# Where expert weights and quantised weights are loaded and prepared in a fused six-layer kernel

### What does this kernel compute?

```python
x = x + _L0_xattn_ref(_layernorm(x), ctx_1024, Wq, Wk, Wv, Wo)      # 16 heads of 64 over 256 context rows
x = x + _L0_attn_ref(_layernorm(x), ...)                             # rotary attention, 16 heads of 16
x = x + _L0_ffn_ref(_layernorm(x), norm1_w, w1, act_scale, act_bias, norm2_w, w2)
x = x + _L1_xattn_ref(ctx_1024, ctx_1024, _layernorm(x), mask, Wv, Wk, Wq, Wo, bo)
x = x + _L1_attn_ref(_layernorm(x), ...)                             # attention with alibi bias
x = x + _L1_ffn_ref(_layernorm(x), gate_w, bias, W1, W3, W2, sw1, sw3, sw2)

# in _L0_ffn_ref, for w1 and w2 (1024 x 256 and 256 x 1024):
def weight_quant(w):
    scale = 1.0 / jnp.clip(jnp.mean(jnp.abs(w)), EPS_Q, None)
    return jnp.clip(jnp.round(w * scale), -1, 1) / scale

# in _L1_xattn_ref, Wv, Wk, Wq are 16 x 16, the same for every head:
q = jnp.einsum('nlhd,ed->nlhe', q, Wq)

# in _L1_ffn_ref: 32 experts, 4 chosen per token, 256 places per expert
h = jax.nn.silu(jnp.einsum('ecd,edi->eci', xe, W1)) * jnp.einsum('ecd,edi->eci', xe, W3)
ye = jnp.einsum('eci,eid->ecd', h, W2)
yrows = ye[eid, posc] * gflat[:, None]
```

### What was edited?

- The weights of each expert are packed on the host into one block of 128 rows of 1,536 bytes, and loaded by one DMA (before: three, with rows of 256, 256 and 512 bytes). Each of the 32 experts has a place of its own in buffers that are free by then: 15 are loaded after the last tile's first layer, 17 after its third. Nothing is loaded for weights among the experts.
- Expert rows are read as two neighbouring table rows per partition (`(p k)` for `(k p)`).
- The per-head matrices come as one host-built block-diagonal array, in place of 24 small DMAs behind a memset.
- The quantised layer's raw weights are loaded behind those of the first stage, into four other buffers, and are summed and rounded by VectorE in pieces between tile 0's attention units (before: all at once, ahead of the copies to `qk`, whose buffer they shared).
- In tile 0 the odd units' scores go to a second PSUM bank, and may start one exponential earlier.
- 64 small multiplications stand at TensorE's beginning, and six `warm` fillings of the run-out grow, by 32 multiplications of 512 columns in all.

```diff
-0:warm.9 1:d_xt   0:warm.16 2:m_out   0:warm.12 1:m_out   0:warm.10 0:c_xt   0:warm.16 0:c_tr   0:warm.13 0:m_out
+0:warm.16 1:d_xt  0:warm.22 2:m_out   0:warm.16 1:m_out   0:warm.13 0:c_xt   0:warm.19 0:c_tr   0:warm.22 0:m_out
...
-        diag = setup.cut(3, P)
-        diag_loads = [(diag[HD * h:HD * h + HD, n, HD * h:HD * h + HD], a["L1_xattn_W" + k])
-                      for n, k in enumerate("qkv") for h in range(P // HD)]
+        diag = const_for_setup([3, P], a["L1_xattn_Wqkv"])
...
-        raw_loads.append((up_raw, chunked(a["L0_ffn_w1T"])))
-        raw_loads.append((down_raw, chunked(a["L0_ffn_w2T"])))
+        up_raw = [prD[:].rearrange("p u k n -> p (u k n)"), prTD[:].rearrange("p u s k n -> p (u s k n)")]
+        down_raw = [prB[:].rearrange("p g c n -> p (g c n)"), prTC[:].rearrange("p g c n -> p (g c n)")]
+        for half in range(2):
+            raw_loads.append((up_raw[half], a["L0_ffn_w1T"][half * P:(half + 1) * P, :]))
+            raw_loads.append((down_raw[half].rearrange("p (c n) -> p c n", n=D),
+                              chunked(a["L0_ffn_w2T"][half * (FF // 2):(half + 1) * (FF // 2), :])))
...
+        free_early = [(raw[:, raw_rest.at:], raw.shape[1] - raw_rest.at), (cx[:].rearrange("p u k d -> p (u k d)"), 4 * KC * D),
+                      (flat2(wo), PAIRS * D)]
+        free_late = [(flat2(wqkv_b), DC * 3 * D), (sq[:], FF), (hid[:], FF), (hq[:].bitcast(F32), FF // 2),
+                     (prB[:].rearrange("p g c n -> p (g c n)"), FF), (down_w[:].rearrange("p c n -> p (c n)").bitcast(F32), FF),
+                     (flat2(wo_b), DC * D), (norm2[:], FF), (qkB[:], 2 * D)]
+        EARLY = len(places(free_early))
+        ex_w = (places(free_early) + places(free_late))[:E]
...
+        def scores_bank(t, u):
+            return psB[:, 0, :] if t.c == 0 and u % 2 else psS[:]
...
             load_x(Tile(0))
-            for dst, src in raw_loads:
-                sp.dma_start(dst, src).then_inc(s_raw, 16)
             for dst, src in first:
                 sp.dma_start(dst, src).then_inc(s_first, 16)
             load_context(Tile(0))
+            for dst, src in raw_loads:
+                sp.dma_start(dst, src).then_inc(s_raw, 16)
             for dst, src in once:
                 sp.dma_start(dst, src).then_inc(s_once, 16)
-            sp.wait_ge(s_setup_pool, 2)
-            for dst, src in diag_loads:
-                sp.dma_start(dst, src).then_inc(s_diag, 16)
...
             def load_weights(e):
-                p = e.par
-                if e.back(2).exists:
-                    sp.wait_ge(ex_weights.sem, ex_weights.at(e.back(2), 0))
-                sp.dma_start(ex_w13[:, p, :, 0:EI], a["L1_ffn_W1"][bass.ts(e.c, D), :].rearrange("(c p) n -> p c n", p=P)
-                             ).then_inc(ex_w_in[p], 16)
-                sp.dma_start(ex_w13[:, p, :, EI:], a["L1_ffn_W3"][bass.ts(e.c, D), :].rearrange("(c p) n -> p c n", p=P)
-                             ).then_inc(ex_w_in[p], 16)
-                sp.dma_start(ex_w2[:, p], a["L1_ffn_W2"][bass.ts(e.c, EI), :]).then_inc(ex_w_in[p], 16)
+                sp.dma_start(ex_w[e.c], a["expert_weights"][bass.ts(e.c, P), :]).then_inc(ex_w_in[e.c >= EARLY], 16)
...
                 if t.c == TILES + 1:
                     sp.wait_ge(tail.sem, tail.at(Tile(TILES - 1), "x1"))
-                    load_weights(Tile(0))
-                    load_weights(Tile(1))
+                    for n in range(EARLY):
+                        load_weights(Tile(n))
+                if t.c == TILES + 2:
+                    sp.wait_ge(ffn.sem, ffn.at(Tile(TILES - 1), "added"))
+                    for n in range(EARLY, E):
+                        load_weights(Tile(n))
...
-                sp.dma_start(ex_x[n], expert_in[bass.ts(e.c, CAP), :].rearrange("(k p) d -> p k d", p=P)
+                sp.dma_start(ex_x[n], expert_in[bass.ts(e.c, CAP), :].rearrange("(p k) d -> p k d", p=P)
...
-            load_rows(Tile(0))
-            load_rows(Tile(1))
-            for c in range(2, E):
+            for c in range(E):
                 load_rows(Tile(c))
-                load_weights(Tile(c))
...
+            for _ in range(64):
+                mm(psB[:, 0, 0:P], onesb[:], onesb[:], True, True)
...
-                if u >= 1:
-                    pe.wait_ge(exp_done.sem, exp_done.at(t, u - 1))
+                if u >= 2 or (u and t.c):
+                    pe.wait_ge(exp_done.sem, exp_done.at(t, u - 1 if t.c else u - 2))
...
             def a_qp(t, c, g):
-                if t.c == 0 and (c, g) == (0, 0):
-                    act.wait_ge(s_setup_dve, 11)
...
             def a_s(t, u):
                 dve.wait_ge(scores_ps.sem, scores_ps.at(t, u))
...
+                if t.c == 0 and u < 2:
+                    sum_weights(u)
+                if t.c == 0 and u == 3:
+                    weight_scales()
+                if t.c == 0 and u >= 4:
+                    quantise_weights(u - 4)
```

More of the change, by code:

```diff
@@ L160 @@
     0:a_tr.6 1:f_up 2:d_av.2 0:a_z.6 2:d_s.3 3:m_xt 0:a_tr.7 0:a_v.0 0:a_z.7 3:m_gu 0:a_v.1 0:a_y 2:d_tr.6
-    2:d_tr.7 2:d_av.3 1:f_ht 2:d_r 1:f_down 3:m_out 2:d_o 0:warm.7 0:b_xt 0:b_qkv 0:warm.9 1:d_xt 2:c_xt 1:d_g
+    2:d_tr.7 2:d_av.3 1:f_ht 2:d_r 1:f_down 3:m_out 2:d_o 0:warm.7 0:b_xt 0:b_qkv 0:warm.16 1:d_xt 2:c_xt 1:d_g
     2:c_qkv 1:d_s.0 0:b_qkt 0:warm.5 0:b_s 1:d_tr.0 2:c_s 1:d_tr.1 1:d_av.0 0:b_tr 1:d_s.1 0:b_av 1:d_tr.2
     0:b_aot 0:b_wo 1:d_tr.3 0:warm.4 2:c_tr 1:d_av.1 1:d_s.2 2:c_av 1:d_tr.4 2:c_aot 1:d_tr.5 2:c_wo 1:d_av.2
-    1:d_s.3 2:m_xt 2:m_gu 0:f_xt 0:f_up 0:warm.16 2:m_out 1:d_tr.6 1:d_tr.7 1:d_av.3 1:d_r 0:warm.4 1:d_o
+    1:d_s.3 2:m_xt 2:m_gu 0:f_xt 0:f_up 0:warm.22 2:m_out 1:d_tr.6 1:d_tr.7 1:d_av.3 1:d_r 0:warm.4 1:d_o
     0:warm.7 0:f_ht 0:warm.3 1:c_xt 0:f_down 1:c_qkv 0:warm.3 0:d_xt 0:d_g 1:c_s 0:d_s.0 0:d_s.1 0:warm.4
     0:d_tr.0 0:d_tr.1 0:warm.4 1:c_tr 0:d_av.0 1:c_av 0:d_s.2 0:d_tr.2 1:c_aot 0:d_tr.3 1:c_wo 0:d_av.1 0:d_s.3
-    0:d_tr.4 1:m_xt 1:m_gu 0:d_tr.5 0:d_av.2 0:warm.4 0:d_tr.6 0:warm.12 1:m_out 0:d_tr.7 0:d_av.3 0:d_r
-    0:warm.4 0:d_o 0:warm.10 0:c_xt 0:c_qkv 0:warm.8 0:c_s 0:warm.16 0:c_tr 0:warm.2 0:c_av 0:warm.4 0:c_aot
-    0:c_wo 0:warm.9 0:m_xt 0:m_gu 0:warm.13 0:m_out 0:warm.45
+    0:d_tr.4 1:m_xt 1:m_gu 0:d_tr.5 0:d_av.2 0:warm.4 0:d_tr.6 0:warm.16 1:m_out 0:d_tr.7 0:d_av.3 0:d_r
+    0:warm.4 0:d_o 0:warm.13 0:c_xt 0:c_qkv 0:warm.8 0:c_s 0:warm.19 0:c_tr 0:warm.2 0:c_av 0:warm.4 0:c_aot
+    0:c_wo 0:warm.9 0:m_xt 0:m_gu 0:warm.22 0:m_out 0:warm.45
 """)
@@ L358, in build @@
         down_w = sb("down_w", [P, FF // P, D], BF16)
-        wsum = sb("wsum", [P, 2])
+        wsum = sb("wsum", [P, 2, 2])
         wmean = sb("wmean", [P, 2])
@@ L377, in build @@
         smA = sb("smA", [P, 2, 3, 2])
-        up_raw = raw[:, 0:DC * FF].rearrange("p (c n) -> p c n", c=DC)
-        down_raw = raw[:, DC * FF:2 * DC * FF].rearrange("p (c n) -> p c n", n=D)
-        raw_loads.append((up_raw, chunked(a["L0_ffn_w1T"])))
-        raw_loads.append((down_raw, chunked(a["L0_ffn_w2T"])))
         xb = sb("xb", [P, 2, D])
@@ L442, in build @@
         part = sb("part", [P, 2, D])
-        s_once, s_diag, s_zero = sem("s_once"), sem("s_diag"), sem("s_zero")
+        up_raw = [prD[:].rearrange("p u k n -> p (u k n)"), prTD[:].rearrange("p u s k n -> p (u s k n)")]
[4 more added lines that the diff above has]
+                              chunked(a["L0_ffn_w2T"][half * (FF // 2):(half + 1) * (FF // 2), :])))
+        s_once, s_zero = sem("s_once"), sem("s_zero")
         s_first, s_raw = sem("s_first"), sem("s_raw")
@@ L457, in build, with places @@
         ex_xT, ex_h = late.cut(2, DC, CAP), late.cut(2, 2, CAP)
-        late = Area(cx[:].rearrange("p u k d -> p (u k d)"))
-        ex_w13, ex_w2 = late.cut(2, DC, 2 * EI, dt=BF16), late.cut(2, D, dt=BF16)
+        raw_rest = late
+        PACKED = (DC * 2 * EI + D) // 2
+        flat2 = lambda t: t[:].rearrange("p a b -> p (a b)")
+        free_early = [(raw[:, raw_rest.at:], raw.shape[1] - raw_rest.at), (cx[:].rearrange("p u k d -> p (u k d)"), 4 * KC * D),
[3 more added lines that the diff above has]
+                     (flat2(wo_b), DC * D), (norm2[:], FF), (qkB[:], 2 * D)]
+        def places(buffers):
+            return [b[:, n * PACKED:(n + 1) * PACKED].bitcast(BF16) for b, size in buffers for n in range(size // PACKED)]
+        EARLY = len(places(free_early))
+        ex_w = (places(free_early) + places(free_late))[:E]
+        assert len(ex_w) == E
         late_rows = [Area(w[:].rearrange("p c n -> p (c n)")) for w in (wq, wkT)]
@@ L679, in mm, with weight_means @@
                 return pe.matmul(out, lhsT, rhs, start=first, stop=last, **kw)
-            pe.wait_ge(s_setup_pool, 8)
-            pe.wait_ge(s_setup_dve, 2)
-            mm(psD[:, 0, 0:2], ones[:], wsum[:], True, True).then_inc(s_setup_pe, 1)
+            pe.wait_ge(s_setup_pool, 7)
+            for _ in range(64):
+                mm(psB[:, 0, 0:P], onesb[:], onesb[:], True, True)
```

(63 more changed lines are left out.)

### What did one profiled run look like?

How to read it: one execution, slowest core, us unless ns; L and a number is a source line. 1 busy time by engine, 2 the same in 40 slices (tenths; PEclk the granted TensorE clock), 3 DMA queues, 4 the chain that set the end, 5 groups by cost and what they waited for, 6 DMA issues and landing times.

```text
span 2993.7 us, 60215 instructions
## 1 busy us (share of the span) xinstructions
PE 2842.6 (95%) x23625; PEld 2303.9 (77%) x23625; DVE 1974.0 (66%) x5687; ACT 1819.6 (61%) x4740; POOL 564.8 (19%) x620
## 2 busy tenths in 40 slices
PE   6899999999999999999999999999999999987872
PEld 4778888888888888888888888888888888864562
DVE  3346667676666766767666676676766667666584
ACT  3466666666676666666667666666666666654241
POOL 0001111111111111111111111111111111112373
PEclk9999999999999999999999999999999999999996
DMA  7301211111001111111100111111110011000398
GB/s 247 98 20 66 71 44 44 41 39 35 26 19 40 39 38 38 38 38 38 33 20 22 37 37 37 37 37 37 37 33 16 26 36 37 21 21 26 85 179 225
DMA packets 150059, 153.99 MB, mean 51 GB/s; under 512 B 34169, under 2 KB 143927, under 8 KB 148976
## 3 DMA queue, kind: packets, MB, share of 16 engines
q1 hardware_dynamic: 133264, 133.37, 14.2%
q0 software_dynamic: 15360, 12.57, 2.7%
q10 hardware_dynamic: 1152, 4.19, 0.3%
HBM read 129.14 MB, written 49.91 MB: 60 GB/s over the span
## 4 chain that ended last, share of the span: by engine, by line
PE 87%; DMA 4%; DVE 3%; SPq 2%; issue 2%; POOL 2%; ACT 1%; POOLq 0%; DVEq 0%
PE psS L679 25%; PE psW L679 19%; PE psC L679 12%; PE psB L679 9%; PE psD L679 9%; PE psW L762 4%; PE psD L943 4%; DMA out_odd<-wv,wkT 1%; PE psC L823 1%; PE psB L823 1%; PE psB L696 1%; SPq L578 1%; PE psC L696 1%; DMA cxT<-out_odd 1%; DMA out_x<-wv,wq 1%
## 5 line engine op out<-in xcount | busy, mean ns | idle before, releaser
L679 PE MATMUL psS<-cxT,qk 128*128 128x256 f32 x2048 | 493.0, 384 | 1.8 <-ACT prA L1092 1.8
L679 PE MATMUL psW<-prTA,cx 128*128 128x256 f32 x2048 | 491.7, 383 | 0.7 <-ACT prTA L1064 0.7
L679 PEld LDWEIGHTS psW<-prTA,cx 128*128 128x128 f32 x2048 | 377.6, 190 | 62.9 <-issue 16.6
L679 PEld LDWEIGHTS psS<-cxT,qk 128*128 128x128 f32 x2048 | 370.5, 191 | 48.0 <-ACT prA L1092 2.2
L1445 DVE TENSOR_REDUCE smA<-psS 128x2 f32<-128x512 f32 x256 | 177.1, 692 | 319.9 <-PE psS L679 317.0
L1292 POOL TENSOR_TENSOR stB<-stB,neg_half 128x1 f32<-128x1 f32 x128 | 70.8, 553 | 1596.3 <-DVE stB L1415 1296.4
L1092 ACT ACTIVATE prA<-psS,smA 128x256 f32<-128x256 f32 x512 | 238.0, 470 | 194.2 <-DVE smA L1445 184.7
L1195 ACT ACTIVATE prD<-prD,smD 128x256 f32<-128x256 f32 x504 | 249.6, 498 | 26.2 <-DVE smD L1633 26.2
L1099 ACT ACTIVATE prA<-prA,smA 128x256 f32<-128x256 f32 x512 | 231.0, 502 | 11.0 <-DVE smA L1450 8.1
L1633 DVE CUSTOM_DVE_ANT_0 prD<-psD,mask_add 128x256 f32<-128x256 f32 x504 | 185.3, 420 | 62.2 <-issue 62.2
L1064 ACT ACTIVATE prTA<-psW 128x512 f32<-128x512 f32 x258 | 153.3, 594 | 96.5 <-PE psW L762 88.8
(11 more groups left out here) (287 smaller groups left out, 6021.5 us busy)
## 6 DMA issues: line engine op xcount, KB each, us to landing
cx<-in_ctx SPq DMA_DIRECT2D x32, 512.0 KB
cxT<-in_ctxT SPq DMA_DIRECT2D x64, 256.0 KB
cxD<-in_ctx SPq DMA_DIRECT2D x32, 512.0 KB, 4.0
cxTD<-in_ctxT SPq DMA_DIRECT2D x64, 256.0 KB, 4.5
expert_in<-in_c_empty_rows SPq DMA_DIRECT2D x32, 289.0 KB, 8.2
mask<-in_mask SPq DMA_DIRECT2D x64, 128.0 KB, 2.7
cx<-in_L_ffn_W SPq DMA_DIRECT2D x96, 64.0 KB, 3.5
wq<-expert_in SPq DMA_DIRECT2D x17, 289.0 KB, 3.9
```

The source lines that it names most:

```text
L679: return pe.matmul(out, lhsT, rhs, start=first, stop=last, **kw)
```

### How fast was the old version?

| what | value |
|---|---|
| time, median of 3 (lowest to highest) | 2991.1 us (2989.41 to 2994.05) |
| the profiled execution: time, and its span | 2995.41 us, 2993.7 us |
| busy over the span: TensorE (PE), VectorE (DVE), ScalarE (ACT), GpSimd (POOL) | 95%, 66%, 61%, 19% |
| 10 to 20 us: PE busy, DVE busy, moved by DMA | 4.93 us, 9.09 us (9 instructions), 349 GB/s |
| 20 to 30 us: the same | 7.33 us, 6.58 us (9 instructions), 335 GB/s |
| 40 to 50 us: the same | 8.05 us, 1.99 us, 19 GB/s |
| 2600 to 2640 us (steady part): PE busy | 40.00 of 40 us |
| 2850 to 2900 us (experts): PE, DVE, POOL busy | 39.41, 41.70, 36.11 of 50 us; 177 GB/s |
| 2960 us to the end (sum): moved by DMA | 325 GB/s |

### What happened to the run time?

The kernel now needs 0.6% less time.

The kernel after takes 2973.83 us (median of 5, 2972.66 to 2976.44), the kernel before 2991.95 us in the same comparison (median of 5): ratio 0.994, 95% interval 0.9927 to 0.9953, so 18 us less. Timed once more in another comparison, beside other runs of before, the ratio was 0.9945 (0.9928 to 0.9961), 16 us. The profiled execution's span is 2970.1 us; that of before was 2993.7 us, and this pair lies further apart (23.6 us) than the medians.

What follows compares the result with a forecast made beforehand. The steady part was taken as bound by TensorE, busy without a gap and unchanged; savings come at two ends where it waits. 2991 - 12 (beginning) - 11 (experts) = 2968 us, range 2954 to 2981 us.

Steps and rivals of the forecast that it cites:

- 12 us from the beginning: Beginning, small loads and tile 0's chain together: net 8 to 16 us saved, likeliest 12 us.
- 11 us from the experts: The 32 experts: shorter scatter-add landings bring the period from about 4.19 to near 3.85 us, 11 us saved.
- One load replaces the 24, which is 10 us less.: Beginning: with one load for 24, constants should be complete near 42 us instead of 52.45 us, 10 us less.
- tile 0's own chain must keep up: Beginning: condition on the constants' 10 us; less waiting for quantisation and units overlapping through the second bank should help.
- It no longer waits for the whole quantisation, some 15 us of VectorE work.: Beginning, tile 0's chain: freed from waiting for some 15 us of VectorE work between 10 and 30 us.
- Units may overlap through the second bank: Tile 0's units, 4.9 us apart, may overlap; exposed VectorE work between them gives back about 4 us of that.
- landings shorten, and a period near 3.85 us gives 11 us.: Experts: with weights gone from the stretch, scatter-adds land sooner; 32 x 0.34 = 11 us saved.
- A good part of it with small weight and row packets.: Experts: DMA engines are 95% busy, a good part of that with small weight and row packets.
- Fillings: 32 more multiplications of 512 columns, about 7 us of TensorE, lie in waits for VectorE; cost at most 1 us.

### Why was the prediction right, and which terms were too large?

Forecast were 2968 us, with 12 us from the beginning and 11 us from the experts, in a range of 2954 to 2981 us. Measured are 2973.8 us, in the range. The two places and what acts there were right, and both terms were too large. **The 16 to 18 us have two causes, and the two parts add:**

- At the beginning tile 0's own chain and 24 small constant loads ended nearly together, and both were shortened: 8.7 us, the whole change less the experts' part alone. What TensorE's fillings in the run-out do is in this number.
- Among the experts GpSimd waited for its scatter-adds to land, and they land sooner once no weights are loaded beside them: 7.8 us, with the experts' part alone at ratio 0.9974.

The sum was tested from the other side too: the whole change, but with the old weight loads back among the experts, was 9.9 us under before, and 9.9 + 7.8 us is 17.7 us. No run had the new beginning alone.

Below, a score unit is one round of tile 0's attention at the beginning: scores, maximum, exponential, and the mix of the unit before.

- **"One load replaces the 24, which is 10 us less."** This step failed as it stood. The chain of waits named SyncE's issue from 40.24 us on, but the chain beside it, tile 0's score units, had ended its fifth at 49.6 us, 3.0 us before the products of layer 4 began at 52.59 us. One load alone saved 5.1 us (ratio 0.9983). The forecast did say that tile 0's chain must keep up, and expected the other edits to make it do so; they did, but mostly in a way that it had not named (next point but one). With all of the edits but this one, tile 0 waited 5.81 us for the last load and was no earlier than before. Neither part is worth 10 us alone; both together moved tile 0's sixth unit from 60.50 to 50.60 us.
- **What the wait cost beside itself.** Of the 4.7 us that the one load gave at tile 0's sixth unit, 1.9 us were TensorE's clock: after standing idle for 2.99 us it ran at a granted clock of 0.62 over the next 4.5 us, that is partly at 1.2 GHz, and the six multiplications took 2.19 us for 1.25. The forecast had no term for it. Where the wait is gone, 1.00 is granted over the same work. The Trainium skill's "TensorE: Matmul & The Clock Gate" (Part 1) says that the array's default is the half clock and that activity releases it. The trace agrees on the release, with 1.00 again over 57.00 to 60.00 us, behind 4.5 us of work; it does not show the default, since 1.00 also stands for the idle stretch from 50.00 to 52.50 us.
- **"It no longer waits for the whole quantisation, some 15 us of VectorE work."** That work ran from 9.36 to 22.7 us before, some 12.5 us of it; the rest of the 15 us were copies for the units. Up to 15.15 us it ran while TensorE waited for its first weights, and then mostly beside TensorE's first multiplications. TensorE's first work on tile 0 (turning its normalised rows) was at 15.15 us before and at 10.12 us after, both released by the landing of the weights `wkT`. So 5.0 of the 6.4 us by which the first score unit came earlier go back to that landing, and only 1.3 us to VectorE's queue. In all profiles with the 2 MB of raw weights ahead of the first stage's it is at 15.2 to 15.4 us, in all with them behind at 9.8 to 10.1 us; the order of the loads was not tried alone.
- **"Units may overlap through the second bank", with about 4 us of quantisation exposed, 2 us net.** The exposure was right, the net was not. After the change four reductions of the raw weights stand in the chain between the first and the third unit, 4.5 us. The overlap took back most of that, but only there: the second unit's scores no longer waited for the first unit's exponential. From the first maximum to the third it takes 11.4 us after (23.04 to 34.47) for 10.5 us before (29.41 to 39.92). Later the bank brings nothing: undisturbed units are 4.87 us apart in both kernels, the time of TensorE's turn, scores and mix with ScalarE's copy between. Two are longer after the change, 5.31 us with the multiplications for the weights' means and 5.94 us with the products of layer 4. To the fifth unit the term comes to 1.4 us lost, not 2 us gained. The rounding pieces cost about nothing: the units of 50.60, 55.47 and 60.33 us are 4.87 us apart with them.
- **The beginning added up.** At the sixth unit it is 6.4 us from the earlier first unit, less 1.4 us on the way to the fifth, and 4.9 us from wait and clock at the products: 9.9 us, not 12. That is one pair of profiles. With the whole new beginning four profiles have this unit at 50.4 to 52.4 us, with the old one two have it at 60.5 and 62.2 us.
- **Experts: "landings shorten, and a period near 3.85 us gives 11 us."** The mechanism was right: median landing 4.6 to 4.0 us, GpSimd's waits for landings 16.6 to 2.9 us. The 134 us that the forecast divides by 32 reach from the first scatter-add to the first load of the closing sum; to the last scatter-add it is 130.1 us. Counted as the forecast counts, the period went from 4.19 to 3.88 us, 10 us in all (from scatter-add to scatter-add, 4.13 to 3.82 us), so this pair of profiles nearly gives the 11 us. The term was too large because its starting point was one execution: 130.1 us in the profile of before, but 124.4 us in another profile with the same experts' part. The experts' part alone was timed at 7.8 us.
- **"A good part of it with small weight and row packets."** Not the packets. With one packed load of 1,536-byte rows per expert, but still among the experts, the kernel took ratio 0.9972, with three loads of 256- and 512-byte rows 0.9967 (the larger row packets kept in both), both over the whole's 0.9945 (timed on another chip); median landings 4.3, 4.6 and 4.1 us. Nearly all of the gain is in having the weights out of the stretch. The Trainium skill's "DMA: Bandwidth & Descriptors" (Specifications) puts line rate at 512 bytes and more per transfer; what packing gained here, 0.3 us of a landing, does not contradict it, but it was not what the time hung on.
- **Fillings, "at most 1 us".** Not timed by themselves. From the scatter of tile 29 to that of tile 31 it is 143.1 and 143.9 us in the two profiles of the kernel after, 146.2 to 146.5 us in the other three with the same fillings, and 145.0 to 146.0 us in the three with the old ones: no clear effect. The forecast had no term for the 64 multiplications at TensorE's beginning, and they show none: its first sixteen multiplications with weights took 3.2 to 3.8 us in the profiles with them and in those without.

### What carries over to other kernels?

A chain of waits shows the one that ended last, not by how much. Before pricing its removal, look up when the next chain arrives at the same wait; the gain stops there, plus what the clock loses behind the wait (5 us in all of a hoped-for 10). A pair of runs, one edit alone and all but that edit, shows it. Where an engine waits for its own transfers to land, bulk loads that could be issued in an earlier, emptier stretch are worth moving even if they are not themselves waited for, and moving them did more than making their packets larger. An engine that is busy for 13 us at the start costs only the part that another then waits for (here 1.3 us); the first weights' place in the order of loads went with four times as much (5.0 us). And a term that is read from one profile carries that profile's luck: compare a second one of the same code where there is one.

### What did the runs show of the hardware that was not expected?

- A single profile of the same stretch is uncertain by some us: the experts took 130.1 and 124.4 us in two profiles with identical experts' code. With the weights out of the stretch, four profiles gave 118.4, 118.5, 119.9 and 120.3 us.
- Idling cost twice on TensorE. With the experts' part alone it stood idle for 4.97 us, until 53.2 us, and then had a granted clock of 0.50 (the lower level, 1.2 GHz) for 5 us:

```profile
53.00:58.00 5.00, 4.82 (x12) 3.96 (x13) 0.00 (x0) 0.00 (x0) 0.00 (x0) 0.50 0.82 235
```

- The same happened in three of the eight profiles at the first expert. TensorE waits there for the last scatter and the first rows, and the clock was lower behind that wait. The time from the first scatter of tile 31 to the first scatter-add was 19.7 to 19.9 us in both profiles of the kernel after and in the one with packed loads among the experts, and 18.2 to 18.4 us in the other five. The windows of the kernel after there:

```profile
2795.00:2798.00 3.00, 0.81 (x4) 0.20 (x2) 0.00 (x0) 0.00 (x0) 0.00 (x0) 1.00 0.61 181
2798.00:2802.00 4.00, 3.87 (x14) 3.02 (x15) 0.00 (x0) 1.19 (x2) 0.00 (x0) 0.64 0.89 305
```

- SyncE needs 0.46 us to issue even a load of 1 KB (3.68 us for 8). With the 24 small loads put back into the kernel after, they took it 11.5 us (39.60 to 51.13 us).
